# Causal attention: all 28 off-diagonal quads of a head summed on GpSimd, with deeper rings and later folds

## The diff under test

GpSimd sums all 28 off-diagonal quads of a head, and the fold none (`SUMMED = ()`). The ring `p` has ten buffers for six; `gmax`, `nm`, `acc` and `ot` have four for two. The maxima run 14 quads ahead for 12. The fold of a group comes three quads after its diagonal one, for one, and the turn of its output one quad behind that; the maxima's rows are turned as late as three quads before their group begins, where they were turned as early as two quads after the maxima. The order of the groups is another. The loops lose their form of a repeated body, and with it the loads, the first scores and the 48 maxima of a head past the last.

```diff
-    ORDER = (1, 6, 3, 5, 0, 7, 2, 4)
+    ORDER = (7, 6, 1, 0, 5, 2, 4, 3)
+    SUMMED = ()
-    LEAD = 12
+    LEAD = 14
-    RING = 6
+    RING = 10
+    GROUPS = 4
+    FOLD_LAG = 3
-    SUMMED = (4, 5, 6, 7)
...
+    def pooled(n):
+        _, _, g, q = quads[n]
+        return q < (g - 1 if g in SUMMED else g)
...
     for n in range(RUN - 1):
         if diagonal(n):
-            at = max([n + 1] + [f + 2 for f in fold_after])
-            fold_after[at], turn_in[at + 1] = n, n
+            at = max([n + FOLD_LAG] + [f + 2 for f in fold_after])
+            if at + 2 < RUN:
+                fold_after[at], turn_in[at + 1] = n, n
+    tail = [n for n in range(RUN) if diagonal(n) and n not in fold_after.values()]
...
-    rows_at = {}
-    for n in range(RUN):
-        if ended(n):
-            at = n + 2
-            while at in fold_after or at in turn_in or at - 1 in turn_in or at in rows_at:
-                at += 1
-            rows_at[at] = ended(n)
+    rows_at, limit = {}, RUN
+    for n in sorted(ended, reverse=True):
+        at = min(limit - 1, begins[ended[n]] - 3)
+        while at in fold_after or at in turn_in or at - 1 in turn_in:
+            at -= 1
+        assert at >= n + 2
+        rows_at[at], limit = ended[n], at
...
-        acc = [sb(f"acc{b}", [P, 2, G], F32) for b in range(2)]
-        ot = [sb(f"ot{b}", [P, G], F32) for b in range(2)]
+        acc = [sb(f"acc{b}", [P, 2, G], F32) for b in range(GROUPS)]
+        ot = [sb(f"ot{b}", [P, G], F32) for b in range(GROUPS)]
...
                 if g in SUMMED:            # fold_group, TensorE
                     for j in range(TPG):
...
                 if g > 0:
-                    pe.wait_ge(sum_done, add_at(i, c))
+                    pe.wait_ge(sum_done, adds_by[n])
...
-            for i in range(HEADS // HPI):
-                group0, quad0 = HPI * NG * i, RUN * i
...
+                for j in range(TPG):
+                    if n + 1 < RUN:
+                        scores(n + 1, j)
+                    if j < len(ahead):
+                        max_chunk(ahead[j])
```

More of the change, by code:

```diff
@@ L782, in attend @@
     LOADS = 7 * DMA
-    SUMMED = (4, 5, 6, 7)
[L785 to L790, removed]
-    ahead_groups = sum(at < AHEAD for at in ends)
[L792 to L831, removed]
+    quads = [(h, k, g, q) for h in range(HEADS) for k, g in enumerate(ORDER) for q in range(g + 1)]
+    chunks = [(h, k, g, t, c) for h in range(HEADS) for k, g in enumerate(ORDER) for t in range(TPG)
+              for c in range(g + 1)]
@@ new lines, in attend, with diagonal @@
+    ends = {chunks.index((h, k, g, TPG - 1, g)): NG * h + k for h in range(HEADS) for k, g in enumerate(ORDER)}
+    begins = [quads.index((h, k, g, 0)) for h in range(HEADS) for k, g in enumerate(ORDER)]
+    def diagonal(n):
+        return quads[n][3] == quads[n][2]
+    def pooled(n):
+        _, _, g, q = quads[n]
+        return q < (g - 1 if g in SUMMED else g)
+    values_by = [0]
+    adds_by = [0]
+    for n in range(RUN):
+        values_by.append(values_by[-1] + (not diagonal(n)))
+        adds_by.append(adds_by[-1] + pooled(n))
@@ new lines, in attend, with freed, coming @@
+    copied_by = [0]
+    for h in range(HEADS):
+        for g in ORDER:
+            copied_by.append(copied_by[-1] + (g > 0))
+    def freed(n):
+        kk = NG * quads[n][0] + quads[n][1]
+        return 0 if pooled(n) else kk + 1
+    def coming(n):
+        return [p for p in range(AHEAD + TPG * n, AHEAD + TPG * (n + 1)) if p < len(chunks)]
+    ended = {}
+    for n in range(RUN):
+        for p in coming(n):
+            if p in ends:
+                ended[n] = ends[p]
+    ahead_groups = sum(at < AHEAD for at in ends)
@@ L871, in attend @@
         pmax = [sb(f"pmax{b}", [P, TPG, NG], F32) for b in range(2)]
-        gmax = [sb(f"gmax{b}", [P, TPG], F32) for b in range(2)]
-        nm = [sb(f"nm{b}", [P, TPG, MROWS], F32R) for b in range(2)]
-        acc = [sb(f"acc{b}", [P, 2, G], F32) for b in range(2)]
-        ot = [sb(f"ot{b}", [P, G], F32) for b in range(2)]
+        gmax = [sb(f"gmax{b}", [P, TPG], F32) for b in range(GROUPS)]
+        nm = [sb(f"nm{b}", [P, TPG, MROWS], F32R) for b in range(GROUPS)]
+        acc = [sb(f"acc{b}", [P, 2, G], F32) for b in range(GROUPS)]
+        ot = [sb(f"ot{b}", [P, G], F32) for b in range(GROUPS)]
         folds = sb("folds", [P, 2 * P], F32)
@@ L879, in attend @@
         st = [ps(f"st{b}", [P, G], F32) for b in range(BANKS)]
-        mx = [ps(f"mx{b}", [P, G], F32) for b in range(MX_BANKS)]
+        mx = [ps(f"mx{b}", [P, G], F32) for b in range(BANKS)]
         pv = ps("pv", [P, G], F32)
@@ L904, in attend, with width @@
         block = ctx.enter_context(nc.Block())
[L906 to L921, removed]
+        def width(n, j):
+            return slice(j * P if diagonal(n) else 0, G)
         @block.sync
         def _(sp):
-            def load_qkv(b, h):
+            out_v = out.rearrange("(t p) (h d) -> h p t d", p=P, d=HD)
+            for h in range(HEADS):
+                b = h % 2
+                if h >= 2:
+                    sp.wait_ge(fold_done, NG * (h - 1))
                 for rows, part in ((0, 0), (1, 0), (2, 1)):
@@ L948, in _ @@
-            sp.wait_ge(out_stored[0], HEADS // 2 * DMA)
-            sp.wait_ge(out_stored[1], (HEADS // 2 + 1) * DMA)
-            sp.wait_ge(y_loaded[0], (HEADS // 2 + 1) * DMA)
+                if h >= 2:
+                    sp.wait_ge(out_ready, h - 1)
+                    sp.dma_start(out_v[h - 2], yh[b][:, :, :]).then_inc(out_stored[b], DMA)
+                    sp.wait_ge(out_stored[b], h // 2 * DMA)
+                sp.dma_start(yh[b][:, :, :], S["y"][h]).then_inc(y_loaded[b], DMA)
+            for h in (HEADS - 2, HEADS - 1):
+                sp.wait_ge(out_ready, h + 1)
+                sp.dma_start(out_v[h], yh[h % 2][:, :, :]).then_inc(out_stored[h % 2], DMA)
@@ L952, in _, with max_chunk @@
+            for b in range(2):
+                sp.wait_ge(out_stored[b], HEADS // 2 * DMA)
         @block.tensor
         def _(pe):
[L954 to L960, removed]
+            def max_chunk(p):
+                h, _, g, t, kc = chunks[p]
+                b = h % 2
                 q = slice(g * G + t * P, g * G + (t + 1) * P)
                 w = (t + 1) * P if kc == g else G
[L963 to L969, removed]
+                if p % MAXES == 0:
+                    pe.wait_ge(qkv_loaded[b], LOADS * (1 + h // 2))
+                if p >= BANKS:
+                    pe.wait_ge(mx_read, p - BANKS + 1)
+                last = pe.matmul(mx[p % BANKS][:, 0:w], qst[b][0:ROWS, q], kst[b][0:ROWS, kc * G:kc * G + w],
+                                 start=True, stop=kc < g)
+                if kc == g:
+                    last = pe.matmul(mx[p % BANKS][:, w - P:w], K["identr"][:, :], K["mask_q"][:, :],
@@ L979, in turn_maxima, with scores @@
                 last.then_inc(nmt_ready, 1)
-            def scores(m, r, b, quad, j, kk):
-                k, g, q = quad
+            def scores(n, j):
+                h, _, g, q = quads[n]
+                m, b = TPG * n + j, h % 2
                 if j == 0 and q == 0:
-                    pe.wait_ge(qrow_ready, kk + 1)
-                if not isinstance(m, int) or m >= BANKS:
+                    pe.wait_ge(qrow_ready, group(n) + 1)
+                if m >= BANKS:
                     pe.wait_ge(p_ready, m - BANKS + 1)
-                kb, w, diag, bank = TPG * q + j, width(quad, j), q == g, st[r % BANKS]
+                kb, w, bank = TPG * q + j, width(n, j), st[m % BANKS]
@@ L989, in scores @@
                 last = pe.matmul(bank[:, w], kst[b][0:ROWS + MROWS, kb * P:(kb + 1) * P],
-                                 qst[b][0:ROWS + MROWS, g * G + w.start:(g + 1) * G], start=True, stop=not diag)
-                if diag:
+                                 qst[b][0:ROWS + MROWS, g * G + w.start:(g + 1) * G], start=True, stop=q < g)
+                if q == g:
                     last = pe.matmul(bank[:, w.start:w.start + P], K["identr"][:, :], K["mask_k"][:, :],
@@ L994, in scores, with values @@
                 last.then_inc(st_ready, 1)
[L996 to L1001, removed]
+            def values(n):
+                h, _, g, q = quads[n]
+                pe.wait_ge(p_ready, TPG * (n + 1))
+                if q == 0 and copied_by[group(n)] > 0:
+                    pe.wait_ge(o_copied, copied_by[group(n)])
                 for j in range(TPG):
@@ L1005, in values, with fold_group @@
                 last.then_inc(pv_done, 1)
[L1007 to L1011, removed]
+            def fold_group(n):
+                h, _, g, _ = quads[n]
+                kk, p = group(n), pt[n % RING]
+                pe.wait_ge(p_ready, TPG * (n + 1))
                 if g > 0:
-                    pe.wait_ge(o_copied, HPI * (NG - 1) * i + opened(h, k) + 2)
+                    pe.wait_ge(o_copied, copied_by[kk + 1])
                     for t in range(TPG):
```

(238 more changed lines are left out.)

135 lines of the change are left out of this document (13 added, 122 removed).

## The computation

```python
x = hidden_states                                   # (1, 4096, 512), float32
xn = layernorm(x)
qkv = xn @ w_qkv.T + b_qkv                          # 16 heads of 32
q, k = rope(q), rope(k)
scores = where(causal, q @ k.T / sqrt(32), lowest)  # 4096 x 4096 per head
attn = softmax(scores) @ v
gate, up = split(xn @ ternary(w_gate_up).T)
mlp = rms_norm(silu(gate) * up) @ ternary(w_proj).T
out = x + attn + mlp
```

## Where the time went without the edit

| what | before |
|---|---|
| median of 3 runs | 3453.16 us (3450.43 to 3453.19) |
| the profiled execution's own time | 3449.21 us |
| its span | 3447.1 us |
| TensorE (PE) busy, whole span | 3153.2 us (91%) |
| VectorE (DVE) busy | 2135.3 us (62%) |
| GpSimd (POOL) busy | 2020.0 us (59%) |
| ScalarE (ACT) busy | 1761.6 us (51%) |
| maxima (L1174) | 2352 instructions, 639 ns each |
| additions on GpSimd (L1246) | 544 + 112 instructions, 2383 and 2380 ns each |
| chain that ended last | PE 34%, POOL 23% of the span |

### Its profile

How to read it: one execution, slowest core, us unless ns; L and a number is a source line. 1 busy time by engine, 2 the same in 40 slices (tenths; PEclk the granted TensorE clock), 3 DMA queues, 4 the chain that set the end, 5 groups by cost and what they waited for, 6 DMA issues and landing times.

```text
span 3447.1 us, 64218 instructions
## 1 busy us (share of the span) xinstructions
PE 3153.2 (91%) x24363; PEld 2216.8 (64%) x24383; DVE 2135.3 (62%) x4184; ACT 1761.6 (51%) x3501; POOL 2020.0 (59%) x1244
## 2 busy tenths in 40 slices
PE   5766767999999979999999999999999999999998
PEld 3555556888888856666666666666666666666665
DVE  6788883333333336666666676666666666666666
ACT  3444443333333306566566565565666566565655
POOL 3444452222222216777787687777777777776876
PEclk9888888999999979999999999999999999999999
DMA  5655645111111150202102112022022022021120
GB/s 180 217 192 187 222 164 229 42 47 49 49 49 49 49 134 1 56 1 56 44 14 56 23 35 56 1 56 56 1 56 56 1 56 50 8 56 31 27 56 7
DMA packets 245860, 234.48 MB, mean 68 GB/s; under 512 B 203680, under 2 KB 203680, under 8 KB 234528
## 3 DMA queue, kind: packets, MB, share of 16 engines
q1 hardware_dynamic: 245600, 230.98, 24.2%
HBM read 142.87 MB, written 88.08 MB: 67 GB/s over the span
## 4 chain that ended last, share of the span: by engine, by line
PE 34%; POOL 23%; ACT 3%; issue 2%; DVE 2%; DMA 0%; POOLq 0%; SPq 0%
POOL acc L1246 22%; PE st L989 9%; PE mx L966 9%; PE pv L1003 7%; PE misc L1026 2%; ACT p L1133 2%; PE misc L1032 2%; PE misc L1040 1%; DVE pmax L1174 1%; PE misc L977 1%; PE st L992 1%; PE misc L1022 1%; PE misc L1015 1%; PE mx L969 1%; DMA vh<-v_heads 0%
## 5 line engine op out<-in xcount | busy, mean ns | idle before, releaser
L1174 DVE TENSOR_REDUCE pmax<-mx 128x1 f32<-128x512 f32 (+3 forms) x2352 | 1398.3, 639 | 729.9 <-PE mx L966 651.9
L1133 ACT ACTIVATE p<-st 128x512 f32<-128x512 f32 (+3 forms) x2308 | 1159.0, 571 | 780.8 <-PE st L989 603.7
L1246 POOL TENSOR_TENSOR acc<-acc,p 128x1024 f32<-128x1024 f32 x544 | 1296.2, 2383 | 66.4 <-POOL acc L1246 31.2
L989 PE MATMUL st<-qst,kst 98*128 98x512 f32 (+3 forms) x2308 | 960.3, 416 | 7.4 <-ACT p L1133 6.3
L966 PE MATMUL mx<-kst,qst 96*128 96x512 f32 (+3 forms) x2352 | 942.1, 404 | 26.5 <-DMA vh<-v_heads 23.6
L989 PEld LDWEIGHTS st<-qst,kst 98*128 98x128 f32 x2308 | 444.2, 193 | 398.5 <-ACT p L1133 210.4
L966 PEld LDWEIGHTS mx<-kst,qst 96*128 96x128 f32 x2352 | 458.4, 195 | 119.2 <-DVE pmax L1174 38.0
L1003 PE MATMUL pv<-p,vh 128*32 128x512 f32 x3584 | 483.9, 612 | 0.0
L1246 POOL TENSOR_TENSOR acc<-p 128x1024 f32<-128x1024 f32 x112 | 266.6, 2380 | 273.1 <-ACT p L1133 229.0
L668 PE MATMUL gu<-m_x_hi,wt 128*128 128x512 f32 x1024 | 399.7, 390 | 24.6 <-DMA wt<-w_ternary 24.6
L669 PE MATMUL gu<-m_x_lo,wt 128*128 128x512 f32 x1024 | 399.5, 390 | 0.0
(11 more groups left out here) (114 smaller groups left out, 4041.6 us busy)
## 6 DMA issues: line engine op xcount, KB each, us to landing
qst<-qk_split SPq DMA_DIRECT2D x51, 512.0 KB, 7.7
kst<-qk_split SPq DMA_DIRECT2D x51, 512.0 KB, 13.5
qk_split<-e_hi SPq DMA_DIRECT2D x64, 256.0 KB, 2.0
qk_split<-e_lo SPq DMA_DIRECT2D x64, 256.0 KB, 2.2
wq<-w_mlp SPq DMA_DIRECT2D x9, 1536.0 KB, 9.6
w_ternary<-wqo SPq DMA_DIRECT2D x8, 1536.0 KB, 6.4
wt<-w_ternary SPq DMA_DIRECT2D x7, 1536.0 KB, 22.4
xg<-x SPq DMA_DIRECT2D x9, 1024.0 KB, 11.9
```

The costliest lines, as they stand in the source:

```text
L989: last = pe.matmul(bank[:, w], kst[b][0:ROWS + MROWS, kb * P:(kb + 1) * P], qst[b][0:ROWS + MROWS, g * G + w.start:(g + 1) * G], start=Tru ...
L1133: act.activation(pt[r % RING][:, j, w], st[(TPG * r + j) % BANKS][:, w], ACT.Exp, scale=SCALE).then_inc(p_ready, 1)
L1174: dve.reduce_max(pmax[k % 2][:, t, kc:kc + 1], mx[c % MX_BANKS][:, 0:w], axis=AX.X).then_inc(mx_read, 1)
L1246: own.step(pool.tensor_tensor(out, a, b, ALU.add))
```

## A guess before measuring

TensorE was taken to bound the attention stage, GpSimd close behind; 130 us per head saves 16 x 3.8 = 61 us, plus 10 of the tail, less some 5 and 4: about 62, giving 3391 us, range 3360 to 3435.

## Measured

The kernel now needs 0.82% less time.

The changed kernel takes 3423.48 us (median; 3422.48 to 3425.34) against 3452.09 us of the kernel before in the same comparison: a ratio of 0.9918, 95% interval 0.9901 to 0.9935, or 28.6 us less. The forecast was about 62 us less.

The account below looks back on a forecast made before the run.

Parts of the forecast that it names:

- the fold's saving: TensorE's fold in attention: 16 extra products for groups 4, 5, 6 and 7 go, 4 x 0.87 = 3.5 us per head.
- Some of the idle time should go: Attention stage: deeper buffers and folds three quads late should remove some of TensorE's 3 to 4 % idle time.
- lag and catch up: Attention stage: ten quad buffers, four accumulators and late folds let GpSimd lag in groups 7 and 6, catch up in 1 and 0.
- The way to the other side: GpSimd's lag outgrows three quads, fold and row maxima stop TensorE, its clock falls: 135.5 us per head, 3475 us; slower 0.10.
- The forecast of 130: Attention stage: 130 us per head expected for 133.8, with TensorE and GpSimd both nearly full; saves 16 x 3.8 = 61 us.
- The ends: After the last head: 48 maxima past it go, 10 us saved; the last additions cost 4 us.
- The start: Before the first quad: eight more maxima stand ahead of it, some 5 us lost.

## Afterwards

### Why the prediction was half right

The main cause of the small gain: with all 28 quads, GpSimd's additions fall 20.9 us behind the exponentials that they add up in the two long groups that the new order puts side by side, TensorE stops once in every head for 3.7 us, and then runs at half clock (1.2 GHz) for 3.4 to 6.8 us. That costs 6.1 us of a head's 132.1, nearly 100 us in all; with half of each addition left out the same kernel took 3324.42 us for 3423.48, and its heads 126.0 us.

1. **That TensorE bounds the attention stage, and that the fold's saving is 0.87 us per group, was right.** The changed kernel with four quads given back to the fold takes 129.5 us per head, with those of the groups 7 and 6 alone 127.8 us, and with none and half of each addition left out 126.0 us: 0.9 us per fold each time, 3.5 us for the four. TensorE is busy 99% of the time between 2400 and 2800 us in all three.

2. **"Some of the idle time should go", put at 0.3 us per head, was far too little for the rings, late folds and order.** With these (and the later turn of the maxima's rows and the longer lead) and the sums as before, the kernel took 3382.67 us, 66.3 us less than the kernel before, and 129.5 us per head for 133.6; the parts were not tried apart. The idle time of the kernel before was no scatter: its trace has 49.2 us of TensorE's waits between 1500 and 3300 us for row maxima that stand behind additions in GpSimd's queue, one longer wait and one shorter in a head, with 3.4 us or more of half clock after the longer one. In the kernel just named no such wait is left. The prediction had only the busy share of a stretch (114.9 of 119 us) and did not ask which wait the rest was.

3. **The step that failed is that deep rings let GpSimd "lag and catch up" at no cost.** I compared averages over a head: 128 us of GpSimd against 130 of TensorE. On average GpSimd did have room: its additions kept their 2.38 us, and it was busy for 361 of 400 us, from 2400 to 2800 us. But a lag has to fit in front of the first instruction that needs its end, not in the head. I put the lag at 33 us of additions beside some 27 of TensorE, but 33 us is the 13 additions of group 7 alone, and group 6 brings 11 more. In the trace the lag is 16.1 us at group 7's last off-diagonal quad and 20.9 us at group 6's, while TensorE has gone on to the row maxima of the group 2, whose preparation stands in the same queue, just ahead of that last quad. Two quads fewer for GpSimd in just these two groups brought the kernel from 3423.48 to 3354.74 us, though TensorE then has 1.74 us more work per head; two quads fewer in the groups 5 and 4 brought it to 3448.44 us. GpSimd's total is the same in both, so it is the lag at that spot and not GpSimd's load.

4. **The way to the other side was the right mechanism at the wrong size, and that the time fell inside the stated range was luck.** As the strongest rival the prediction had the row maxima and the fold stop TensorE, its clock fall, and a head take 135.5 us, 3475 us in all (its own terms make it 3479). The stop and the fall of the clock came, at 6.1 us per head, but beside 4.1 us that the rings, late folds and order saved and 3.5 us of the fold: 133.6 - 4.1 - 3.5 + 6.1 = 132.1 us, which is what a head took (each term is the difference of two kernels, so the sum has to close). The forecast of 130 had 0.3 us saved where 4.1 were, and nothing lost where 6.1 were; that 3423.48 us lies between the 3360 and 3435 us that were given is these two errors cancelling in part.

5. **Moving the waiting instruction forward in the queue did not help.** With the maxima two quads further ahead the wait for the row maxima was gone, and the fold of the group 6 waited 4.25 us per head for the additions themselves; the kernel took 3449.39 us.

6. **The ends came out near the forecast.** From the first exponential of the last head to the end took 145.1 us before and 139.2 us after, 5.9 us less, of which a head's own 1.5 us are to be taken off: 4.4 us, where the 48 maxima past the end had been put at 10 us saved and the last additions at 4 us lost, 6 together. The two were not measured apart. The start was 1.9 us later, for 5 forecast.

The clock's part is as the Trainium skill has it in "TensorE: Matmul & The Clock Gate", section "HAM oscillation — how this bites in real kernels": a loop in which TensorE's wait is long enough for its clock to fall begins its next turn at the low clock, and pays this in every turn. This trace agrees: one stop of some 3.7 us and 6.8 us (in five heads of 16, 3.4 us) at the granted share 0.50 behind it, in every head, and 1.00 between 2400 and 2800 us in the kernels without the stop; only that here the wait is for another engine and not for a transfer.

The two parts of the change do not add up: the changed kernel with the sums as before took 66.3 us less than the kernel before, the kernel before with all sums on GpSimd, the old rings and the old order, 21.0 us less, and both together 28.6 us. What was not tried is the new rings with the old order of the groups, which would tell how much of the 20.9 us lag is the order's.

### What to carry to other kernels

When work moves to an engine with just enough room on average, add up its lag along the stage and compare it with the first instruction of the bounding engine that needs its result: the fit per head said yes here, the 20.9 us after two long groups said no. Short operations that another engine waits for come late when they share a queue with bulk work that runs late, and moving them forward gains nothing while a second wait stands right behind: here the kernel with the maxima two quads further ahead took 3449.39 us. And ask of a bounding engine's last few idle per cent which wait they are before you book them as scatter: here they were two waits per head, with a slower clock behind one of them, and removing them was worth more than the instructions saved (4.1 for 3.5 us per head).

### What the runs showed of the hardware that I had not expected

A stop of TensorE costs more than itself, and not always the same. In the kernel before, the granted clock was at half (1.2 GHz) for 3.4 us behind a stop of 2.62 us, and for 6.8 us behind one of 2.56 us three heads earlier; 13 of its 16 heads had the shorter stretch, three the longer. Behind the stops of some 3.7 us of the changed kernel it was 6.8 us in eleven heads and 3.4 us in five, with the very same program in each head. So two kernels with the same total of TensorE's waits (49.2 and 48.5 us between 1500 and 3300 us) spend different times at half clock there: 54.6 us before, 75.1 us after.

GpSimd's addition of 1,024 float32 per partition took 2.37 to 2.38 us in every kernel that has it. In the Trainium skill, "GPSIMD Engine Reference", section "Elementwise — side-by-side cycle accounting", an addition of 2,048 is given as 4497 ns, which makes an estimate of 2.25 us for one of this size; the trace's 2379 ns is 6% above it, and the trace decides.
